# Rebuilding the preparation and the first three steps of a fused graph-attention and quantised feed-forward kernel

### What is the reference?

```python
def gnn(x, sec, sen, W1, b1, W2, b2, W3, b3, W4, b4):     # x layernormed, sec = sen = adj
    q = x @ W1.T + b1
    k = x @ W2.T + b2
    att = einsum('bnd,bmd->bnm', q, k) / 28.0
    dia_att = softmax(where(mask0, NEG, att))              # mask0: adj == 0, mask1: adj == 1
    prior_att = softmax(where(mask0, NEG, 2.0 * sec + 4.0 * sen))
    fusion_att = softmax(where(mask0, NEG, dia_att * prior_att))
    g_x1 = fusion_att @ x @ W3.T + b3
    no_self_att = softmax(where(mask1, NEG, att))
    g_x2 = no_self_att @ g_x1 @ W4.T + b4
    return g_x1 + g_x2

def ffn(x, weight_t, bias):
    x_int8 = clip(round(x / 0.02), -128, 127).astype(int8)
    return (x_int8 @ weight_t) * 0.0002 + bias

x = x + gnn(layernorm(x), adj, adj, ...)                   # x: 64 graphs x 128 nodes x 384
x = x + ffn(layernorm(x), ...)                             # weights 384 x 384
```

### What was edited?

GpSimd makes the two bias sums: it scales the three row blocks of a weight by a bias column each and adds them (`folded`), and TensorE reduces the result over partitions with a vector or tile of ones (`filler`) in five short products; `bwide` and the six products with it go, and the column bias no longer passes through a masked diagonal on VectorE. W1 and W2 are loaded in row blocks, x(0) in two halves, and the W1 W2 products run row block by row block. TensorE's filler products ahead of the first transposes are 5 calls instead of 10. For groups 0 to 3 `xh` is made directly from `x_t`, half by ScalarE and half by GpSimd, VectorE (GpSimd for group 3) writes the normalised x to SBUF, and VectorE makes the whole of `xl`. The second half of the columns of `yw` is split by ScalarE and GpSimd. Steps 0, 1 and 2 have orders of their own: `bounds`, `exp_prior`, the statistics of the next group, `row_stats` of step 1 and the order of the transposing DMAs move. In step 1 TensorE no longer waits for `xl_done` ahead of the q products. From step 3 on the program is as before.

```diff
@@ -409,18 +408,19 @@
                              adj_dram[bass.ds(g, 1)].rearrange("k n g m -> (k n) g m")
                              ).then_inc(adj_loaded[slot], 16)
-            def load_w(n, w):
-                sp.dma_start(w_in[:, n, :, 0:D], w.rearrange("(c p) d -> p c d", p=P)
-                             ).then_inc(w_loaded, 16)
-
+            def load_rows(n, k, w, loaded):
+                sp.dma_start(w_in[:, n, k, 0:D], w[P * k:P * (k + 1), :]).then_inc(loaded, 16)
             first = Step(sp, 0, True)
             for w, n, loaded in ((W4, 3, w4_loaded), (W3, 2, w3_loaded)):
                 for k in range(C):
-                    sp.dma_start(w_in[:, n, k, 0:D], w[P * k:P * (k + 1), :]).then_inc(loaded[k], 16)
-            load_x(first, 0, 0)
-            load_w(1, W2)
-            load_w(0, W1)
+                    load_rows(n, k, w, loaded[k])
+            for h, loaded in enumerate((x_first, x_loaded[0])):
+                graphs = slice(2 * h, 2 * h + 2)
+                sp.dma_start(x_t[:, 0, graphs], x_dram[0][:, graphs]).then_inc(loaded, 16)
+            for k in range(C):
+                for n, w in ((1, W2), (0, W1)):
+                    load_rows(n, k, w, w_loaded[k // 2])
...
@@ -478,10 +478,15 @@
                     return
                 if within(t, 1):
                     normalised_t(t, half, xh_done, xh, xt_hi, xt_hi_in)
+                if c and t.value == 2:
+                    quantised_t(t, t - 1, (0, G))
+                if b and t.value < 3:
+                    p_t(t)
+                    f_t(t)
+                if within(t, 1):
                     normalised_t(t, half, xl_done, xl, xt_lo, xt_lo_in)
-                if c:
+                if t.value > 2:
                     quantised_t(t, t - 1, (0, G))
-                if b:
                     p_t(t)
                     f_t(t)
...
@@ -544,14 +549,12 @@
                         pe.matmul(ps[:, 7, 0:P], filler[:], filler[:], start=True, stop=True)
                 pe.wait_ge(prep_chain, 1)
-                fill(10)
+                fill(5)
                 pe.wait_ge(ident_ready, 1)
                 for n, loaded in ((3, w4_loaded), (2, w3_loaded)):
                     accs = [take() for i in range(C)]
                     for k in range(C):
-                        if n == 2 and k == 0:
-                            fill(2)
-                        elif (n, k) != (3, 0):
+                        if (n, k) != (3, 0):
                             fill(1)
                         pe.wait_ge(loaded[k], 16)
                         for i in range(C):
@@ -559,30 +562,37 @@
                                               w_in[:, n, k, P * i:P * (i + 1)], ident[:])
                             if k == C - 1:
                                 mm.then_inc(prep_pe, 1)
-                pe.wait_ge(b9_loaded, 16 * 3)
-                pe.transpose(take()[:, 0:3 * C], b9[:], ident[0:3 * C, 0:3 * C]).then_inc(prep_pe, 1)
+                    if n == 3:
+                        pe.wait_ge(b9_loaded, 16 * 3)
+                        pe.transpose(take()[:, 0:3 * C], b9[:], ident[0:3 * C, 0:3 * C]).then_inc(prep_pe, 1)
                 pe.wait_ge(prep_sb, C)
                 for i in range(C):
                     summed(take(), D, lambda k: w_in[:, 2, k, P * i:P * (i + 1)], lambda k: w4t[:, k, :])
-                pe.wait_ge(w_loaded, 2 * 16)
-                pe.wait_ge(prep_sb, 2 * C + 1)
-                for i in range(C):
-                    summed(take(), D + 1, lambda k: w_in[:, 0, k, P * i:P * (i + 1)],
-                           lambda k: w_in[:, 1, k, :])
-                    if i == 0:
-                        pe.wait_ge(y_max_ready, 1)
-                        pe.transpose(max_bank[:, BY_Y], c_diag[:, BY_Y], ident[:]).then_inc(y_max_shared, 1)
-                pe.wait_ge(bwide_ready, 2)
-                summed(take(), D + 1, lambda k: bwide[:, 0, k, :], lambda k: w_in[:, 1, k, :])
-                summed(take(), D, lambda k: bwide[:, 1, k, :], lambda k: w4t[:, k, :])
-                pe.wait_ge(prep_sb, 1 + 4 * C)
+                accs = [take() for i in range(C)]
+                for k in range(C):
+                    pe.wait_ge(w_loaded[k // 2], 16 * (4 if k < 2 else 2))
+                    for i in range(C):
+                        mm = pe.matmul(accs[i][:, 0:D + 1], w_in[:, 0, k, P * i:P * (i + 1)], w_in[:, 1, k, :],
+                                       start=(k == 0), stop=(k == C - 1))
+                        if k == C - 1:
+                            mm.then_inc(prep_pe, 1)
+                        if (k, i) == (0, C - 1):
+                            pe.wait_ge(max_ready, 1)
+                            pe.transpose(max_bank[:, BY_Y], c_diag[:, BY_Y], ident[:]).then_inc(max_shared, 1)
+                columns = take()
+                pe.wait_ge(pool_made, 2 * FOLD)
+                for j in range(C):
+                    pe.matmul(columns[:, j:j + 1], c_sum[:, P * j:P * (j + 1)], filler[:, 0:1], start=True, stop=True)
+                pe.matmul(columns[:, C:C + 1], filler[:], c_sum[:, D:D + 1], start=True, stop=True).then_inc(prep_pe, 1)
+                pe.matmul(take()[:, 0:D], filler[:], b_sum[:], start=True, stop=True).then_inc(prep_pe, 1)
+                pe.wait_ge(prep_sb, 1 + 3 * C)
                 pe.wait_ge(yw_ready, 1)
             def a_maxima():
-                pe.wait_ge(a_max_ready, 1)
+                pe.wait_ge(max_ready, 2)
                 pe.transpose(max_bank[:, BY_A], c_diag[:, BY_A], ident[:])
-                pe.transpose(max_bank[:, BY_V], c_diag[:, BY_V], ident[:]).then_inc(a_max_shared, 1)
+                pe.transpose(max_bank[:, BY_V], c_diag[:, BY_V], ident[:]).then_inc(max_shared, 1)
...
@@ -657,9 +667,11 @@
                 pe.wait_ge(xt_lo_in, landed(t, 1))
                 for p, n in enumerate(FIRST[0:6]):
                     if p == 2:
+                        pe.wait_ge(prep_sb, 1 + 4 * C)
                         a_maxima()
                     if p == 4:
                         pe.wait_ge(v_ready, 1)
+                        pe.wait_ge(pool_made, 2 * FOLD + 2 * C)
                     if p == 5:
                         pe.wait_ge(prep_sb, 2 + 4 * C)
...
@@ -865,31 +876,44 @@
                 nc.scalar.activation(identb[:], ident[:], ACT.Copy).then_inc(ident_cast, 1)
                 for i in range(C):
                     copy(w4t[:, i])
+                act.wait_ge(prep_pe, C + 1)
+                nc.scalar.activation(w_in[:, 1, :, D], ps[:, C, C:2 * C], ACT.Copy)
+                copy(bcol[:].rearrange("p n c -> p (n c)"))
+                for half in range(2):
+                    for i in range(C):
+                        copy(y32[:, i, D * half:D * (half + 1)])
+                x_first_high(0)
+                act.wait_ge(scale_ready, 1)
+                weights_y(0)
                 for i in range(C):
-                    copy(y32[:, i, 0:D])
-
-                act.wait_ge(prep_pe, 2 * C + 1)
-                nc.scalar.activation(w_in[:, 1, :, D], ps[:, 2 * C, C:2 * C], ACT.Copy)
-                copy(bcol[:].rearrange("p n c -> p (n c)"))
-                first = Step(act, 0, True)
+                    copy(a32[:, i])
+                copy(c4[:])
+                weights_y(1)
+
+            def weights_y(h):
+
+                cols = slice(D * h, D * (h + 1))
                 for i in range(C):
-                    copy(y32[:, i, D:2 * D])
-                x_norm(first, 0, (0, G // 2))
-                act.wait_ge(xn_half, 1)
-                x_high(first, 0)
-                copy(a32[:, 0])
-                act.wait_ge(y_scale_ready, 1)
-                for i in range(C):
-                    nc.scalar.activation(yw_hi[:, i, 0:2 * D], y32[:, i], ACT.Copy,
+                    nc.scalar.activation(yw_hi[:, i, cols], y32[:, i, cols], ACT.Copy,
                                          scale=w_scale[:, BY_Y:BY_Y + 1]).then_inc(yw_hi_ready, 1)
-                for i in range(1, C):
-                    copy(a32[:, i])
-                copy(c32[:])
-                copy(b3w4[:])
+
+            def bias_product():
+
+                act.wait_ge(prep_pe, 3 + 4 * C)
+                nc.scalar.activation(b3w4[:], ps[:, 6, 0:D], ACT.Copy).then_inc(prep_sb, 1)
+
+            def x_first_high(g):
+
+                act.wait_ge(nm1_done, g + 1)
+                act.wait_ge(xt_hi_in, landed(Step(act, 0, True), g))
+                for i in range(G // 2):
+                    ins = nc.scalar.activation(xh[:, :, i], x_t[:, g, i].rearrange("p (c m) -> p c m", c=C), ACT.Identity,
+                                               bias=nm1[:, i:i + 1], scale=rs1[:, i:i + 1])
+                ins.then_inc(xh_done, 1)
             def weights_high():
-                act.wait_ge(a_scale_ready, 1)
+                act.wait_ge(scale_ready, 2)
                 nc.scalar.activation(a_hi[:], a32[:, :, 0:D], ACT.Copy,
```

(252 more changed lines are left out.)

176 lines of the change are left out of this document (95 added, 81 removed).

### What does the profiler show before the change?

One profiled execution on the slowest core, in us unless ns is written; L12 is line 12 of the kernel. 1 busy time (PEld: TensorE's weight loads), 2 busy tenths in 40 slices (PEclk: granted clock), 3 DMA queues, 4 the chain that ended last, 5 costly groups with the idle time before them and its releaser, 6 DMA issues.

```text
span 464.4 us, 9583 instructions
## 1 busy us (share of the span) xinstructions
PE 447.4 (96%) x3058; PEld 271.8 (59%) x3058; DVE 418.7 (90%) x1024; ACT 355.4 (77%) x876; POOL 240.1 (52%) x409
## 2 busy tenths in 40 slices
PE   9999999999999999999999999999999999998846
PEld 7555565555656565565656565565656565565523
DVE  2898898999999999999999999999999999888975
ACT  4676959697887969697887969697887969667752
POOL 0548358563637474563637473563637474542445
PEclk9999999999999999999999999999999999999997
DMA  8916366686896869686786969797886969443163
GB/s 276 286 36 199 85 137 126 129 191 131 184 180 143 182 169 203 141 178 125 177 185 142 176 175 196 124 199 131 186 176 144 179 168 138 80 68 44 37 103 136
DMA packets 140724, 70.44 MB, mean 152 GB/s; under 512 B 107001, under 2 KB 140674, under 8 KB 140674
## 3 DMA queue, kind: packets, MB, share of 16 engines
q1 hardware_dynamic: 133264, 58.82, 56.0%
q0 software_dynamic: 7392, 11.01, 15.6%
q10 hardware_dynamic: 18, 0.00, 0.0%
HBM read 19.88 MB, written 23.59 MB: 94 GB/s over the span
## 4 chain that ended last, share of the span: by engine, by line
PE 72%; DVE 10%; issue 7%; ACT 5%; POOL 3%; POOLq 0%; DVEq 0%; ACTq 0%
PE ps L591 71%; ACT ex L923 2%; DVE st L1169 2%; DVE y_lo L1294 1%; DVE q_lo L1318 1%; DVE xl L1187 1%; POOL rs L1711 1%; POOL u L1743 1%; DVE yw_lo L1247 1%; ACT ps L947 1%; ACT w_in L987 1%; ACT x L947 0%; DVE f L1398 0%; DVE x L1307 0%; ACT y_hi L918 0%
## 5 line engine op out<-in xcount | busy, mean ns | idle before, releaser
L591 PE MATMUL ps<-yw_hi,xt_hi 128*128 128x385 f16 (+1 forms) x384 | 125.2, 326 | 0.5 <-ACT b3w L861 0.5
L591 PE MATMUL ps<-yw_hi,xt_lo 128*128 128x385 f16 (+1 forms) x384 | 125.0, 325 | 0.0
L591 PE MATMUL ps<-yw_lo,xt_hi 128*128 128x385 f16 (+1 forms) x384 | 124.9, 325 | 0.0
L923 ACT ACTIVATE ex<-masked,ebias,k_att 128x128 f32<-128x128 f32 x192 | 92.0, 482 | 7.8 <-DVE ebias L1350 4.0
L1294 DVE TENSOR_TENSOR y_lo<-ps,y_hi 128x385 f16<-128x385 f32 (+1 forms) x128 | 67.1, 545 | 5.7 <-ACT y_hi L918 3.6
L918 ACT ACTIVATE y_hi<-ps 128x385 f16<-128x385 f32 (+1 forms) x128 | 57.8, 479 | 10.1 <-PE ps L591 10.0
L1846 POOL TENSOR_TENSOR x_t<-x_t,b 128x384 f32<-128x384 f32 x64 | 61.9, 1002 | 0.0
L1743 POOL TENSOR_TENSOR u<-ex 128x128 f32<-128x128 f32 x64 | 27.0, 447 | 67.1 <-ACT ex L923 67.1
L965 ACT ACTIVATE q_hi<-ps,c_s 128x512 f16<-128x512 f32 x48 | 32.9, 686 | 34.8 <-PE ps L591 34.8
L591 PE MATMUL ps<-xt_lo,a_hi 128*128 128x512 f16 x144 | 54.6, 379 | 0.0
L591 PE MATMUL ps<-xt_hi,a_lo 128*128 128x512 f16 x144 | 54.6, 379 | 0.0
(11 more groups left out here) (160 smaller groups left out, 1035.4 us busy)
## 6 DMA issues: line engine op xcount, KB each, us to landing
x_t<-x SPq DMA_DIRECT2D x16, 768.0 KB, 6.6
out<-brow SPq DMA_DIRECT2D x14, 768.0 KB, 4.5
out<-w_in POOLq DMA_DIRECT2D x14, 768.0 KB, 7.2
adj_t<-adj SPq DMA_DIRECT2D x16, 256.0 KB, 3.2
w_in<-L_gnn_W SPq DMA_DIRECT2D x6, 192.0 KB, 4.1
w_in<-L_gnn_W SPq DMA_DIRECT2D x2, 576.0 KB, 8.0
out<-w_in SPq DMA_DIRECT2D x1, 768.0 KB, 3.6
out<-w_in SPq DMA_DIRECT2D x4, 192.0 KB, 2.9
```

The costliest lines, as they stand in the source:

```text
L591: mm = pe.matmul(acc, st, mv, start=(opens and n == 0), stop=(closes and n == len(pairs) - 1))
L923: ins = nc.scalar.activation(ex[:, kind, i], masked[:, kind, i], ACT.Exp, bias=ebias[:, kind, i:i + 1], scale=k_att[:], accum_out=esum[:, ...
```

### How fast was the old version?

| | us |
|---|---|
| device time, median of 3 | 468.43 |
| profiled execution, its own time | 466.38 |
| its span | 464.4 |
| TensorE (PE) busy | 447.4 (96%) |
| VectorE (DVE) busy | 418.7 (90%) |
| ScalarE (ACT) busy | 355.4 (77%) |
| GpSimd (POOL) busy | 240.1 (52%) |
| chain that ended last | PE 72%, DVE 10%, issue 7%, ACT 5%, POOL 3% |

### What was predicted before the run?

TensorE was taken to bound the kernel; a first step about 3.6 us earlier, with reordering gains set against extra VectorE and GpSimd work, took 468.4 us to 464.8 us, range 462.2 to 467.4.

### Did it help?

Slower: a run takes 3.0% more time than it did.

The changed kernel took 483.19 us (median of 4 executions, 479.88 to 484.17) against 468.8 us, a ratio of 1.0299 with a 95% interval of 1.024 to 1.0358. It is slower by about 14 us, where 464.8 us was forecast.

A forecast was written before the change was run, and what follows sets the result against it.

The forecast's parts named there:

- TensorE bounds the kernel and an earlier start is kept to the end: Whole kernel: TensorE busy 353.59 of 354.00 us in steady steps, so a microsecond gained at its first fp16 product stays.
- What is taken from TensorE, 5.2 us: Preparation: fewer fillers and no spread bias products let TensorE alone reach the first step at 19.6 instead of 24.85 us.
- The spread products: Preparation: two products with spread biases, 2.10 us each, overlapping a little, some 4.1 us taken from TensorE.
- the short products: Preparation: one product of 384 columns and four tiny ones replace the spread bias products, costing TensorE about 0.9 us.
- Half of the fillers: Preparation: half of TensorE's filler block of 3.99 us goes, saving about 2.0 us.
- GpSimd's sum over W2 (its three row blocks scaled and added) ready at 21.0 us: Preparation: three scalings at 0.68 us and two additions at up to 1.61 us, 5.3 us from about 15.7 us.
- the first step start at 21.2 us: End of preparation: the first step should start at about 21.2 us, a gain of 3.6 us.
- The low x of group 0 ready at 17.6 us and landing near 21 us: Preparation: VectorE makes the low x whole, ready near 17.6 instead of 21.40 us; turned by DMA, it lands near 21 us.
- Reordering gives back half a microsecond at best, and VectorE's normalisation and GpSimd's splitting cost as much: Steps 0 to 2: reordering returns at most 0.5 us; extra normalisation and splitting may cost TensorE as much in steps 0 and 1.
- Its rival: GpSimd's queue delivers low weights or x late; 5 to 6 us of pauses make 470 us; slower by over 0.5%: 0.07.

### Why was the prediction wrong?

The forecast was 464.8 us, a gain of 3.6 us; the kernel took 483.19 us, ratio 1.0299 (1.024 to 1.0358). The main cause is the order of work on GpSimd in the program's steps 0 to 2. The rebuilt program puts bias additions, coefficients and a normalisation ahead of the row sums and the products of exponentials that the softmax chain needs, and TensorE waits for the end of that chain. With only that order put right, every operation kept, the kernel took 474.72 us, ratio 1.0105 (1.007 to 1.014), so by the ratios 9.1 of the 14 us were gone. Below, a step in time lasts from VectorE's reading of one step's scores to its reading of the next: step 1 ends as the scores of step 1 are read.

- **TensorE bounds the kernel and an earlier start is kept to the end: right, and it cuts both ways.** From step 4 on the two kernels run 15.75 us apart with no change at all; every microsecond lost in the first four steps was kept.
- **What is taken from TensorE, 5.2 us: the right work, but half the size.** The spread products went as said, and TensorE ended its large products at 19.92 us, 4.4 us before the last of its bias products had ended in the kernel before (24.33 us). But the short products that replace them took 1.78 us where 0.9 us was forecast, so without its waits TensorE would have been 2.6 us ahead. Half of the fillers was priced at 2.0 us of 3.99; the first ten rows of them take 2.5 us in either kernel, so the other ten, those that went, had taken 1.5 us, and of that 0.54 us was left at the first product of W3 and W4 (7.90 us against 8.44). None of this bound the start, as two other paths came later.
- **GpSimd's sum over W2 (its three row blocks scaled and added) ready at 21.0 us: mis-sized.** It was ready at 23.34 us. The forecast priced a scaling at 0.68 us from a row with two operations (multiply, add); the new scalings have one operation and took 1.25 us in the sum over W4, and 1.36 to 1.71 us in that over W2. Written with two operations they took 0.58 to 0.68 us. The two additions took 1.03 us each and not 1.61, which gave 1.1 us back. The forecast also let the first step start at 21.2 us, 0.2 us behind this sum, though it put short products of 0.9 us between them: by its own terms the start was 21.9 us and the gain 2.9 us.
- **The low x of group 0 ready at 17.6 us and landing near 21 us: wrong.** VectorE's two operations for it took 4.4 us and ended at 20.02 us, and the DMA that turns the high x was 5.96 us in issue behind loads of later data, so the low x landed about 26.3 us. With those loads issued behind the turning DMAs and with two-operation scalings alone, the kernel took 478.68 us, ratio 1.0201, 4.6 us less than the changed one; the two parts were not run apart. So the first step, forecast for 21.2 us, started at 26.41 us in the changed kernel, 1.56 us later than in the kernel before.
- **The clock was left out.** TensorE, hardly ever idle before, stood still for 3.57 and 1.14 us and then ran at a mean granted clock of 0.57 for 6.6 us, most of it at 1.2 GHz. With filler products in both pauses the clock stayed at 2.4 GHz in the profiled execution and the scores of step 0 were read 2.5 us earlier, but the median time was 481.59 us, not resolved from 483.19. The Trainium skill, "TensorE: Matmul & The Clock Gate", section "What's actually happening", says that the array's clock is gated by how busy it has been, and "the default state is throttled, and activity releases the throttle"; the trace agrees with the direction, as the clock was 1.00 ahead of the pauses and 0.57 behind them.
- **Reordering gives back half a microsecond at best, and VectorE's normalisation and GpSimd's splitting cost as much: this is the step that failed.** Steps 1 to 3 lasted 10.4 us longer than before. The forecast weighed the work that was added and not its place. Its rival, that GpSimd delivers the low weights or the x of groups 1 and 2 late and loses 5 to 6 us, looked at GpSimd's queue but at the wrong customers: the waits of steps 1 to 3 were for the turned p, the quantised x and the low halves of q and of the product of f and p. The additions of group 0 ran at 50.80 us instead of 42.37, ahead of the row sums; and between these and the product of exponentials GpSimd stood idle for 3.44 us until VectorE had the statistics that its coefficients need. In step 2 the high x and the normalisation of x(3), 3.9 us, and four additions of 0.97 us stood ahead of that product, in step 3 eight additions. Additions alone do not tell: the kernel before had eight there in step 2 and four in step 3, which fitted or nearly so. From the reading of the scores to that product the changed kernel took 9.8, 9.2 and 10.2 us in steps 1, 2 and 3, the kernel before 5.5, 7.9 and 6.6 us, and the one with GpSimd's order and the start of the first step put right 5.2, 6.3 and 6.8 us.

With GpSimd's order put right, the turning DMAs ahead of the loads and two-operation scalings the kernel took 472.18 us, ratio 1.006 (1.0041 to 1.0079): still no gain. What remains lies in step 0 (1.7 us) and above all in step 1 (3.25 us longer than before), where VectorE has 4.35 us more to do: the normalisation of x(2) and the statistics of x(2), which stood in step 0 before. Its cause stays open between load and order. TensorE stood still for 1.79 us there until VectorE had made the low half of the product of f and p, which stands in VectorE's program behind the statistics of x(3) and the low x of group 2. Moving the normalisation from ahead of the softmax work to behind it gave 473.1 us, no gain; but in both places it stood ahead of that low half, and the profiled execution also ran with a granted clock of 0.60 for 4 us behind the pause. VectorE was busy for 22.43 of the 24.38 us of the step, so an estimate by these rows is 1.3 us of load and up to 1.95 us of order. Neither taking work away nor putting the low half first was tried. How the 9.1 us divide among the three reorderings was not run apart either; the step lengths of the kernel with all these edits put 2.3 us in step 1, 1.8 us in step 2 and 3.7 us in step 3.

### What carries over to other kernels?

When work is handed to an engine with time to spare, its idle time is not the test: list what it does in program order and ask which result another engine's critical chain takes from it next, and whether the new work stands ahead of that. An operation that waits for another engine counts with its wait: here 3.44 us of idle time stood ahead of a product that was due. Work nobody waits for soon, such as a bias added to a later residual, goes into the hole behind it; here a change of order of that kind was worth 9 us. Where a start is to be brought forward, count every wait that comes due there, the DMA queue and its order too: by the times measured here, shortening one would only have uncovered the next. And where a profile names one releaser of a wait, check what else the program waits for at that place: here the row named a DMA that had landed some 0.7 us before the wait ended, and bringing that DMA 4 us forward gained nothing.

### What did the runs show of the hardware?

- A scaling of a 128x384 fp32 tile by a column on GpSimd took 1.25 us with one operation and 0.58 us with two (times a, plus 0). Group rows of GpSimd, first 30 us (busy, mean ns), the changed kernel:

```profile
L1939 POOL TENSOR_SCALAR part_sum<-w4t,bcol 128x384 f32<-128x384 f32 x2 | 2.5, 1250 | 0.0
L1942 POOL TENSOR_TENSOR b_sum<-b_sum,part_sum 128x384 f32<-128x384 f32 x2 | 1.9, 932 | 0.2
```

and the kernel in which the scalings had two operations:

```profile
L1939 POOL TENSOR_SCALAR part_sum<-w4t,bcol 128x384 f32<-128x384 f32 x2 | 1.1, 580 | 0.0
```

  The Trainium skill, "GPSIMD Engine Reference", section "Engine selection", calls an operation with one input roughly line-rate and one with two inputs about twice as slow as on VectorE. By these rows a one-input scaling of one operation was slower than a two-input addition (1250 against 932 ns); only with two operations was it the faster one. The measurement decides.
- GpSimd and VectorE operations take longer beside each other. The two additions of `c_sum` took 1.00 and 1.06 us in the changed kernel, and three VectorE operations that ran beside them and the scalings behind them took 2.96 us in all, against 2.33 us beside two-operation scalings alone. In the kernel with GpSimd's order and the start put right the first took 2.37 us (18.57 to 20.94 us), beside VectorE's 1536-column subtraction, which ran until 20.09 us, and the second, behind it, 0.86 us. VectorE's four normalisations took 2.26 us beside GpSimd's high x (step 1 of that kernel) and 1.64 us where they had been moved behind the softmax work, away from it. The same page, section "Specifications", says that the two engines share their SBUF interfaces, with "contention with DVE instructions in a 2-port perf mode or with two SBUF inputs"; the subtraction, which has two such inputs, and the addition beside it agree with that.
- The issue of a transposing DMA lasted from 1.3 to 5.96 us. That of the first high x took 1.53 to 1.54 us in the four kernels in which 1.2 MB of loads had been put behind it. With these loads ahead of it, it took 2.68 us in the kernel before, where it was issued at 18.13 us, 4.46 us in the changed kernel with fillers (16.99 us) and 5.96 us in the changed kernel (16.47 us).
